# One tail slot fewer, an earlier fill block, PE's expert numbers read ahead, gate ahead of velocity, and the drive scaled on ACT

## The edit

The number of slots goes from 72 to 71, and the tail, which ran in pairs, ends with a single slot. PE reads the expert numbers of the next pair after the up multiplication of the second slot of a pair, where it read them between two pairs. SP fetches the blank rows at the start of the ending, ahead of its other work, in place of stage 6 where it first waited until all rows were sent; the fetch of slot 50 moves from stage 7 to stage 5. In tiles with expert slots, ACT does the gate ahead of the velocity scaling in stages 1, 3, 5 and 7, and DVE does the product ahead of the next state in stages 1 and 5 as well. The scaling of the drive and the addition of the bias go from one DVE operation of 128 x 256 to four ACT activations of 128 x 64.

```diff
--- before.py
+++ after.py
@@ -41,7 +41,7 @@
 REGION = TOKENS + P
 NO_ROWS = E * REGION
 TAGS = 4
-SLOTS = (TOKENS * 2 + E * (P - 1)) // P + 1
+SLOTS = (TOKENS * 2 + E * (P - 1)) // P
 GROUPS = (2,) * 16
 FIRST_OF = [sum(GROUPS[:g]) for g in range(len(GROUPS) + 1)]
 GM = max(GROUPS)
@@ -166,7 +166,7 @@
 
 
 NTAIL = (SLOTS - XFIRST) // 2
-assert SLOTS % 2 == 0
+assert (SLOTS - XFIRST) % 2 == 1
 
 
 def build(nc, drive, cond, rows, coupling, bias, gate, gate_bias, up, down, out, xs):
@@ -417,6 +417,9 @@
                     all_sent(sp, listed_now)
                     expert_rows_in(pos, 0, row[0])
                     e = experts_of(pos, 0, 3 if last else 2)
+                if last:
+
+                    sp.dma_start(io[:, 0, 0, 0:ROW], xs[NO_ROWS:NO_ROWS + P, :]).then_inc(s["fill_in"], 16)
                 for i in range(GS):
                     if pos.tiles(GS, 0, i) in LOAD_AT:
                         e, is_up = LOAD_AT[pos.tiles(GS, 0, i)]
@@ -434,11 +437,7 @@
                         drive_in(pos, 1)
                     if experts and i == 7:
                         expert_tags_in(pos, 1, row[1], e[1])
-                    if last and i == 6:
-
-                        all_sent(sp, len(GROUPS))
-                        sp.dma_start(io[:, 0, 0, 0:ROW], xs[NO_ROWS:NO_ROWS + P, :]).then_inc(s["fill_in"], 16)
-                    if last and i == 7:
+                    if last and i == 5:
 
                         expert_rows_in(pos, 2, row[2])
                 return (row[2], e[2]) if last else None
@@ -452,6 +451,7 @@
             third_job = tile_part(ENDING, False, True, True, True)
 
             sp.wait_ge(s["todo_rdy"], len(GROUPS))
+            all_sent(sp, len(GROUPS))
             pos = tail_pos(0)
             expert_rows_in(pos, 1, rows_of(pos, 1, 2)[1])
             expert_tags_in(pos, 0, *third_job)
@@ -465,6 +465,10 @@
                 expert_tags_in(pos, -1, row[-1], e[-1])
                 expert_rows_in(pos, 1, row[1])
                 expert_tags_in(pos, 0, row[0], e[0])
+            pos = tail_pos(NTAIL)
+            row = rows_of(pos, -1, 1)
+            expert_rows_in(pos, 0, row[0])
+            expert_tags_in(pos, -1, row[-1], experts_of(pos, -1, 0)[-1])
             end = Pos(0, xjobs=SLOTS)
             expert_tags_in(end, -1, rows_of(end, -1, 0)[-1], experts_of(end, -1, 0)[-1])
             sp.wait_ge(s["y_free"], 16 * SLOTS)
@@ -591,6 +595,7 @@
             for it in range(1, NTAIL):
                 for x in range(2):
                     add_result(tail_pos(it), x - 1)
+            add_result(tail_pos(NTAIL), -1)
             add_result(Pos(0, xjobs=SLOTS), -1)
 
         @block.scalar
@@ -622,10 +627,21 @@
                 act.wait_ge(s["z_rdy"], pos.tiles(STEPS, 0, st + 1))
                 act.activation(drv[st][:], drv[st][:], ACT.Copy, scale=1.0 / 3.0).then_inc(s["third_rdy"], 1)
 
+            def drive_of(pos, st):
+
+                act.wait_ge(s[f"drv_in{st}"], pos.tiles(16, 0, 16))
+                for c in range(NC):
+                    last = act.activation(drv[st][:, c], drv[st][:, c], ACT.Identity, scale=DT / 2,
+                                          bias=bias_sb[:, c:c + 1])
+                last.then_inc(s["d_rdy"], 1)
+
             tanh_of(Pos(0), 0)
             for n, (_, cols, hi, _) in enumerate(first_pieces):
                 act.wait_ge(s[f"w_in{n}"], 16)
                 act.activation(hi, first_buf[n][:, 0:cols], ACT.Copy, scale=SW).then_inc(s["w_hi"], 1)
+
+            act.wait_ge(s["bias_rdy"], 1)
+            drive_of(Pos(0), 0)
 
             def gate_of(pos, j):
 
@@ -655,14 +671,14 @@
 
             def tile_part(pos, chain, ffn, experts, before):
                 for i in range(GS):
+                    if experts and i % 2:
+                        gate_of(pos, i // 2)
                     if chain and i % STAGES:
                         velocity(pos, i)
 
                     if before and i == 0:
                         hidden_lead(pos, -1)
-                    if ffn and i in (1, 3):
-                        gate_of(pos, i // 2)
-                    if experts and i in (5, 7):
+                    if ffn and not experts and i in (1, 3):
                         gate_of(pos, i // 2)
                     if ffn and i in (2, 4):
                         hidden_lead(pos, i // 2 - 1)
@@ -679,6 +695,10 @@
                                 piece_scaled(act, n)
                         if i % STAGES == 1:
                             third(pos, i // STAGES)
+                        if i == 0:
+                            drive_of(pos, 1)
+                        if i == STAGES and pos.tile < TILES - 1:
+                            drive_of(Pos(pos.tile + 1), 0)
                         if i % STAGES == STAGES - 1:
                             st = i // STAGES
                             if ffn and st == 0:
@@ -692,9 +712,9 @@
                     if experts and i == 7:
                         weighted(pos, 0, 2)
 
-            def tail_part(pos):
-
-                for x in range(2):
+            def tail_part(pos, slots=2):
+
+                for x in range(slots):
                     gate_of(pos, x)
                     weighted(pos, x - 1, x - 1)
                     hidden_lead(pos, x)
@@ -707,7 +727,8 @@
             hidden_lead(pos, -1)
             for it in range(NTAIL):
                 tail_part(tail_pos(it))
-            weighted(Pos(0, JOBS0[TILES + 1] + 2 * NTAIL, SLOTS), -1, -1)
+            tail_part(tail_pos(NTAIL), 1)
+            weighted(Pos(0, JOBS0[TILES + 1] + 2 * NTAIL + 1, SLOTS), -1, -1)
 
         @block.vector
         def _(dve):
@@ -724,17 +745,6 @@
             for n, (_, cols, hi, lo) in enumerate(first_pieces):
                 dve.wait_ge(s["w_hi"], n + 1)
                 stt(lo, first_buf[n][:, 0:cols], SW, hi, ALU.mult, ALU.subtract).then_inc(s["w_lo"], 1)
-            dve.wait_ge(s["bias_rdy"], 1)
-
-            def next_tile(pos):
-                return Pos(pos.tile + 1)
-
-            def drive_of(pos, st):
-
-                dve.wait_ge(s[f"drv_in{st}"], pos.tiles(16, 0, 16))
-                stt(drv[st][:], drv[st][:], DT / 2, bias_sb[:].rearrange("p (c o) -> p c o", o=1).to_broadcast([P, NC, B]),
-                    ALU.mult, ALU.add).then_inc(s["d_rdy"], 1)
-
             def base_of(pos, i, ffn):
 
                 k, st = i % STAGES, i // STAGES
@@ -971,7 +981,7 @@
                     if chain and i == STAGES:
                         state_rest(pos, 0)
 
-                    if ffn and i == 3 or experts and i == 7:
+                    if ffn and i == 3 or experts and i in (1, 5, 7):
                         hidden(pos, i // 2)
                     if routed:
                         routing(g, table[i][2])
@@ -983,11 +993,7 @@
                         routing(g, table[i][3])
                     if chain:
                         sums(pos, i)
-                        if i == 0:
-                            drive_of(pos, 1)
-                        if i == STAGES and more:
-                            drive_of(next_tile(pos), 0)
-                    if ffn and i == 1 or experts and i == 5:
+                    if ffn and not experts and i == 1:
                         hidden(pos, i // 2)
                     for n in LO_AT.get(pos.tiles(GS, 0, i), ()):
                         if not BY_POOL[n]:
@@ -1006,8 +1012,8 @@
 
                         dve.tensor_scalar(fill_idx[:], count[:], slots_of, None, ALU.add).then_inc(s["fill_rdy"], 1)
 
-            def tail_part(pos, flush=False):
-                for x in range(2):
+            def tail_part(pos, flush=False, slots=2):
+                for x in range(slots):
                     if flush and x == 1:
                         dve.wait_ge(s[f"x_t_in{(XFIRST + 1) % 2}"], 16 * ((XFIRST + 1) // 2 + 1))
                         list_out(len(GROUPS) + 1)
@@ -1015,7 +1021,6 @@
                     hidden_rest(pos, x)
 
             dve.wait_ge(s["set_up"], 1)
-            drive_of(Pos(0), 0)
             for n in range(TILES + 1):
                 if n == 1:
                     dve.wait_ge(s["stored"], 16)
@@ -1031,6 +1036,7 @@
             tail_part(pos, True)
             for it in range(1, NTAIL):
                 tail_part(tail_pos(it))
+            tail_part(tail_pos(NTAIL), slots=1)
 
         @block.tensor
         def _(pe):
@@ -1184,13 +1190,16 @@
                         list_row(group_of(pos.tile - 1) + 1)
                 return e if last else None
 
-            def tail_part(pos, e):
-
-                for x in range(2):
+            def tail_part(pos, e, slots=2, ahead=2):
+
+                for x in range(slots):
                     expert_up(pos, x, x, e[x])
+                    if x == 1:
+                        following = experts_of(pos, 2, 2 + ahead)
                     pe.wait_ge(s["y_rdy"], pos.xjobs(x - 1))
                     down_of(pos, x - 1, expert(e[x - 1]))
                     turn_of(pos, x)
```

(11 more changed lines are left out.)

## The program it belongs to

```python
def derivative(q, p, drive):                       # called 4 times per time step
    dq = q - q ** 3 / 3.0 - p + drive + tanh(q) @ coupling.T + bias
    dp = EPSILON * (q + ALPHA - BETA * p)
    return dq, dp
# q_trace: the 64 x 64 = 4096 states, drive = x at that time step
shared = (silu(g) * y) @ shared_dw.T               # y, g = split(q_trace @ shared_gw.T), 704 wide each
scores = sigmoid(xf @ gate_w.T)                    # xf = q_trace as 4096 x 512
topk_idx = top_k(scores + gate_bias, 2); w = scores at topk_idx, normalised to sum 1
for e in range(8):
    we = sum(where(topk_idx == e, w, 0), -1)
    g_e, u_e = split(xf @ up_w[e].T, 2)            # 352 wide each
    out += (silu(g_e) * u_e) @ down_w[e].T * we[:, None]
result = x + shared + out
```

## Baseline

| | |
|---|---|
| median of 3 runs | 1386.74 us (1386.49 to 1388.06) |
| profiled execution, own time | 1387.69 us |
| its span in the profile | 1386.0 us |
| PE busy | 1230.2 us (89%) |
| DVE busy | 1068.4 us (77%) |
| ACT busy | 641.0 us (46%) |
| POOL busy | 838.6 us (61%) |
| drive scaling on DVE (L735) | 64 operations, median 414 ns |
| product on DVE (L949) | 136 operations, mean 518 ns |
| gate on ACT (L633) | 136 activations, mean 459 ns |

### Its profile

The page is one execution under the profiler, slowest core; times in us unless marked ns, Lnnn a source line. Parts: engine busy times, 40 slices in busy tenths (PEclk is TensorE's granted clock), DMA queues, the critical chain, the costliest instruction groups (busy, mean ns, idle before and its releaser), DMA issues.

```text
span 1386.0 us, 45976 instructions
## 1 busy us (share of the span) xinstructions
PE 1230.2 (89%) x17700; PEld 879.6 (63%) x17700; DVE 1068.4 (77%) x3018; ACT 641.0 (46%) x1662; POOL 838.6 (61%) x1004
## 2 busy tenths in 40 slices
PE   3676667768999999999999999999999999989996
PEld 3555555555677676767676767677777777645553
DVE  7898898898888897889787888888888888631111
ACT  4655555554444544444444544444544454312221
POOL 5666767676666656665666675766666665542222
PEclk9898888899999999999999999999999999999999
DMA  7332324122433334343434343434344334355554
GB/s 250 128 93 93 116 88 131 36 55 55 79 79 63 79 58 94 52 90 58 86 61 94 63 92 54 94 63 89 68 78 78 72 75 64 85 154 83 86 83 62
DMA packets 172357, 117.19 MB, mean 85 GB/s; under 512 B 136112, under 2 KB 144432, under 8 KB 170864
## 3 DMA queue, kind: packets, MB, share of 16 engines
q1 hardware_dynamic: 156016, 76.16, 24.7%
q0 software_dynamic: 16128, 38.09, 13.7%
HBM read 39.95 MB, written 47.00 MB: 63 GB/s over the span
## 4 chain that ended last, share of the span: by engine, by line
PE 58%; DVE 22%; issue 6%; POOL 6%; ACT 6%; DMA 1%; SPq 0%; POOLq 0%; DVEq 0%
PE ps_g L1071 14%; PE ps_u L1071 14%; PE ps_y L1085 10%; PE ps_rk L1047 6%; PE ps_rk L1052 6%; PE ps_rk L1048 6%; POOL expert_rows L539 2%; DVE tanh L760 2%; DVE th L810 2%; DVE arena L319 2%; PE ps_t L1078 2%; DVE q L785 2%; DVE tanh L747 2%; DVE base L766 2%; ACT th L610 1%
## 5 line engine op out<-in xcount | busy, mean ns | idle before, releaser
L1047 PE MATMUL ps_rk<-th,cw 128*128 128x64 f16 x4096 | 282.3, 195 | 99.2 <-ACT th L610 87.8
L1047 PEld LDWEIGHTS ps_rk<-th,cw 128*128 128x128 f16 x4096 | 262.6, 99 | 118.3 <-ACT th L610 96.2
L1085 PE MATMUL ps_y<-arena,ht 128*128 (+3 forms) x1224 | 293.3, 385 | 1.8 <-DVE ht L953 1.6
L1048 PE MATMUL ps_rk<-th,cw 128*128 128x64 f16 x4096 | 282.0, 195 | 0.0
L1071 PE MATMUL ps_g<-arena 128*128 x864 | 261.2, 315 | 12.5 <-issue 6.3
L512 POOL TENSOR_TENSOR vel<-q,p 128x256 f32<-128x256 f32 x256 | 229.2, 895 | 60.5 <-DVE q L785 44.6
L523 POOL TENSOR_TENSOR p<-p,vel 128x256 f32<-128x256 f32 x192 | 143.7, 748 | 196.3 <-DVE base L766 119.0
L1048 PEld LDWEIGHTS ps_rk<-th,cw 128*128 128x128 f16 x4096 | 257.2, 99 | 6.4
L1071 PE MATMUL ps_u<-arena 128*128 x864 | 261.0, 315 | 0.0
L1071 PE MATMUL ps_g<-arena,qp 128*128 128x352 f16 x768 | 233.8, 317 | 0.0
L1071 PE MATMUL ps_u<-arena,qp 128*128 128x352 f16 x768 | 233.4, 317 | 0.0
(11 more groups left out here) (138 smaller groups left out, 2281.0 us busy)
## 6 DMA issues: line engine op xcount, KB each, us to landing
arena<-in_up SPq DMA_DIRECT2D x10, 1408.0 KB, 7.5
result<-res SPq DMA_DIRECT2D x33, 256.0 KB, 2.0
drv<-in_drive SPq DMA_DIRECT2D x64, 128.0 KB, 2.2
res<-in_rows SPq DMA_DIRECT2D x32, 256.0 KB, 3.7
arena<-in_down SPq DMA_DIRECT2D x20, 256.0 KB, 5.1
arena<-in_down SPq DMA_DIRECT2D x10, 192.0 KB, 6.1
arena<-expert_rows SPq DMA_TRANSPOSE x72, 4.1
tok<-expert_rows SPq DMA_DIRECT2D x72, 0.5 KB, 1.8
```

The source lines that it names most:

```text
L1047: mm(ps_rk[:, o], lo, th[:, 0, k], start=o == k == 0, stop=False)
L1048: mm(ps_rk[:, o], hi, th[:, 0, k], start=False, stop=False)
L1085: last = mm(ps_y[:], ht[0:hn, a, k], weights(hn, b, UP + k * N, N), start=first and k == 0 and a == b, stop=final and k == len(HK) - 1 and ...
```

## Measured

Faster: a run takes 1.7% less time than it did.

The changed kernel takes 1363.61 us (median of 4 runs, 1362.97 to 1365.19) against 1386.96 us of the kernel before: ratio 0.9832, 95% interval 0.9815 to 0.9849. The profiled execution took 1363.36 us, with a span of 1361.6 us; the two spans differ by 24.4 us.

A forecast was written before the change was run, and what follows sets the result against it. PE was taken as the limit in expert tiles and the tail, DVE as busiest before about 320 us. From 1386.7 us, 17.5 us for ending and tail and 4 us for tiles gave 1365 us, between 1357 and 1373.

The forecast's parts named there:

- ending and tail: Behind the expert tiles: one slot fewer, reads moved, shorter waits and a higher clock give together 17 to 18 us.
- the tiles: Tiles with and without experts: 3 us from the drive leaving DVE, 1 us from early gate and product.
- One slot fewer: Tail: a pair takes 12.56 us with 0.7 us bare issue, so dropping one slot gives 5.9 us.
- The first slots of the tail: Start of the tail: waits of 2.25 and 3.99 us for slots 50 and 52 shrink, and the clock stays up.
- the wait for slot 50 vanishes: Start of the tail: slot 50's fetch stood behind the blank rows' fetch; PE's 2.25 us wait should vanish.
- 2.5 us off the wait for slot 52: Start of the tail: blank writes begin some 5 us earlier, giving back 2.5 us of PE's 3.99 us wait.
- the clock stays up: Start of the tail: without the waits PE's clock should stay up too, about 2 us.
- PE's reads of the expert numbers behind an up multiplication: Tail, between pairs: nine issue gaps shrink by about 0.55 us each, giving 5 us.
- The gate ahead of velocity and the product ahead of the next state: Tiles with experts: early gate and product trim some of PE's 2% idle time, 1 us.
- The price that the forecast named: Tiles with experts: velocity comes later in return for early gate and product, so only 1 us is gained.
- The drive scaled on ACT: First eight tiles: DVE loses two operations of 0.41 us per tile, about 7 us, half on the path: 3 us.
- The way to a slower kernel: Expert tiles: state waits for the up multiplication, 0.42 us in 96 stages, 40 us, ending about 1409 us; chance of slower 0.03.

## Looking back

### Why the prediction was right, and where it was not

The forecast was 1365 us, as 17.5 us from ending and tail and 4 us from the tiles; measured were 1363.61 us. The total and the place of most of the gain came out as forecast, but not every step did.

- **The main cause** is the ending and the tail, forecast at 17.5 us. With them alone, and the tiles as before, the kernel took 1368.7 us against 1387.35 us, ratio 0.9856; the whole change has 0.9832. In the traces the stretch from the last stored shared result to the end gave 18.6 of 24.4 us. Three things add up in it, told in the next three points. With each part altered alone against the changed kernel, the ratios give 5.1 us a slot, 8.5 for the reads, 4.4 for the first slots, 4.6 for the order and 1.1 for the drive, 23.7 us in all, against 23.3 us of the whole change. The intervals allow some 3 us to either side of each difference between two ratios.
- **One slot fewer, 5.9 us forecast.** It held: with two slots more than the changed kernel has, the steps from slot to slot behind slot 52 stayed at 5.85 us, and the time went to 1375.92 us, ratio 0.9905. PE's work sets the price of a slot, as half of a pair's period less its gap had said.
- **The first slots of the tail, 6.75 us forecast:** with the blank rows fetched early, 2.25 us as the wait for slot 50 vanishes, 2.5 us off the wait for slot 52, and 2 us as the clock stays up. The waits' mechanism was right and the size too large: 4.6 us in the traces, of which 2.9 are waits and 1.7 the clock, and 4.4 us by the ratios when the blank rows were fetched late again (1369.97 us, PE waiting 2.18 us for slot 50 and 5.47 us for slot 52). Measured up to slot 52's transposition, the five traces with the same code for these slots gained 3.5 to 5.1 us. The term that was mis-sized is what is left of the waits. Slot 50 is no longer waited for, but slot 51 took over 1.09 us of it in this trace; and slot 52 is still waited for 2.22 us, where 1.5 were expected. In the traces of four other kernels with the same ending, PE waited 2.87 to 3.66 us for slot 52. The first four blank writes did begin right behind the sent rows, 5.7 us sooner, but the other four stand in POOL's order behind a result write that has to wait for its job, and the last of them came only 3.7 us sooner. The clock's part is not shown to come from the fetch. In the changed kernel the up multiplication behind the first wait took 3.59 us, where it took 5.26 us (granted clock 0.68) behind the 2.25 us wait of the kernel before; but with the blank rows late again it also took 3.59 us, at 1.00, behind a wait of 2.18 us. Behind the wait for slot 52 it took 5.25 us before and 5.26 us after.
- **PE's reads of the expert numbers behind an up multiplication, 5 us forecast, 7.8 us measured.** Measured, this was the largest term of the tail, and the most mis-sized one. The prediction took the marked idle time, 0.7 us, less the 0.16 us that a like read had left elsewhere. In fact the long step of a pair was 0.87 us longer than the short one, and behind the second up multiplication the read left nothing. That the 0.17 us above the marked time are the first matmul behind a stop, which cannot overlap with one before it, is argued: in the chain it counts 0.32 us and its followers 0.15. With the reads put back between pairs the kernel took 1372.64 us, ratio 0.9893, with nine stops of 5.8 us in total.
- **The gate ahead of velocity and the product ahead of the next state, 1 us forecast, 3.7 to 4.7 us measured.** This step failed. It took PE's idle share of 2% as the room there was, and of that a part. With the old order put back alone the kernel took 1370.61 us, ratio 0.9865, and 23 expert tiles took 838.93 us in place of 835.20. The waits that the order removed stood in the list of waits, at the transpositions' weight loads: 20.9 us in 34 waits for the product, of which the matmul rows show only 7.1 us. After the change 2.6 us are left. The price that the forecast named is real as well: velocity comes later, and with it the sum of p on POOL, for which DVE waits 0.8 us in every second tile, and PE then 0.9 us for tanh's low half, which was not waited for before. So PE's idle time in the matmul rows is nearly the same in both traces (18.7 us before, 17.6 us after, from 360 to 1174 us), while the tiles got 0.2 us shorter each; how the rest divides over waits that those rows hide is not settled.
- **The drive scaled on ACT, 3 us forecast, nothing measured.** This step failed too. With the drive put back on DVE the kernel took 1365.82 us, ratio 0.984 against 0.9832, and stored the shared result of its eighth tile at 353.48 us against 353.06. That DVE is the busiest engine in the first tiles (37.45 of 40 us) did not mean that these two operations were waited for: POOL waited for the scaled drive once in the whole kernel before, at its start. The 1.4 us by which this store came sooner than in the kernel before are no gain of it either: in four kernels whose code is the same up to there, it lies between 353.06 and 354.97 us.
- **The way to a slower kernel,** a state that waits for the gate in each of 96 stages, 40 us, did not come. Only PE's wait of 0.9 us in every second tile appeared. PE's up multiplication ends before its coupling matmuls of the next stage begin, so gate and velocity can both be done while those run; that is argued from the order of PE's work, and the two halves of the new order, on ACT and on DVE, were not tried apart.

Two errors of size and two steps that failed nearly cancelled: +2.8 and +3.7 us against -2.1 and -3. That the total lies within 1.4 us of the forecast is therefore luck in good part; the place of the gain, ending and tail, was foreseen (17.5 against 18.6 us).

### What to carry to other kernels

Where one engine works through equal jobs, take the period between equal instructions, not the marked idle time, as the price of a stop: here 0.87 us against 0.7. Put register reads that an engine needs for its next job behind a long run of its own instructions; nine such moves gave 7.8 us here with no work taken away. Ask of an operation on the busiest engine who waits for its result before it is moved: the drive was waited for once, and its move was worth nothing, while a reordering that cut PE's waits for the product from 34 to 10 gave about 4 us.

### What the runs showed of the hardware

The accumulating writes of the results run one at a time, and with steps of 5.85 us the tail has come close to them. Timeline of POOL near the end, kernel with the drive on DVE:

```profile
1329.29 1.56 POOL L561 DMA_INDIRECT result<-y,tok  x1 [4.18 <-DMA result<-arena,tok]
1334.98 1.56 POOL L561 DMA_INDIRECT result<-arena,tok  x1 [4.14 <-DMA result<-y,tok]
1340.67 1.58 POOL L561 DMA_INDIRECT result<-y,tok  x1 [4.12 <-DMA result<-arena,tok]
1347.39 1.57 POOL L561 DMA_INDIRECT result<-arena,tok  x1 [5.14 <-DMA result<-y,tok]
```

Each was released by the landing of the one before, not by ACT's product. Two come 5.69 us behind the one before and one 6.72, and the shortest distance in this tail is 5.51. So a delay is hardly caught up: from the last transposition of a tail slot to the end of the span it was 13.23 us in the changed kernel, 14.37 us here and 15.85 us with the blank rows fetched late. The same ending and tail took 146.69, 148.45, 148.56 and 149.16 us in four traces. Against the first, this lag makes 0.2 to 1.1 us of the difference, and the time up to slot 52's transposition, with its waits, 1.1 to 1.7 us. In the kernel before, with 6.28 us a slot on average, POOL mostly waited for ACT. From 1262 us on it did so ahead of 16 of 19 writes there, and still ahead of 13 of 17 in the trace of the changed kernel, against none of 17 in the trace shown. So the writes are close to the pace of PE, but did not set it. The Trainium skill, "DMA: Bandwidth & Descriptors", section "Anatomy of one DMA — SWDGE (gpsimd) path", puts such a transfer at 2.0 us plus its bytes over 436,000 a microsecond. By that page a 256 KB write would be an estimate of 2.6 us; the traces of this case show more for the accumulating ones, medians of 4.6 to 5.2 us from issue to landing in the tail (4.84 us for one in the changed kernel's chain), and the measurement decides.

Four activations of 128 x 64 took 1.05 us on ACT together, 336 ns each and starting some 0.24 us apart, where one activation of 128 x 256 on the same tile takes 417 ns. The Trainium skill, "VectorE: DVE Perf Modes", section "The TRN2 errata — SBUF-src ops pay a fixed extra latency per instruction", says that many small operations pay a fixed cost each. Its row for ScalarE gives an estimate of 240 ns for 64 columns; the trace agrees in the distance between the starts, not in the 336 ns that one of them takes. ACT was busy 51% of the span, and with the drive back on DVE the kernel was no faster, so it cost nothing that the runs can tell.
